# A decoder layer on one core: the first set's shift rows sent between the query transfers, and ten context steps in other slots

## The edit

Of half 1's spread, the transfers of keys stay where they are behind the store, but the lines of ones and zeros now come ahead of them. The twelve query transfers are split into six (terms 0 to 2) and six (terms 3 to 5); between the two stand the shift rows of set 0 and the load of context chunk 7. The context steps 12 to 21 move from slots 12, 14, ... 30 to slots 13, 15, 17, 18, ... 24: so the norm of chunk 3 stays in slot 18, the key, value, turn and norm steps that stood in slots 20, 22, 24, 26 stand in 19, 20, 21, 22, and the key and value of chunk 5 go from 28 and 30 to 23 and 24. All later steps keep their slots.

```diff
-        def fill_queries(eng, k, done, h, pairs=slice(0, NP)):
+        def fill_queries(eng, k, done, h, pairs=slice(0, NP), terms=slice(0, TERMS)):
...
-            for i, part_no in enumerate(QPART):
+            for i, part_no in list(enumerate(QPART))[terms]:
...
-        CHUNK_SLOTS = list(range(12)) + list(range(12, 32, 2)) + [d for d in range(32, 56) if d % 8 != 7] + list(range(56, 63)) + [67]
+        CHUNK_SLOTS = list(range(12)) + [13, 15] + list(range(17, 25)) + [d for d in range(32, 56) if d % 8 != 7] + list(range(56, 63)) + [67]
...
             store_parts(1)
-            spread_parts(1, slice(0, NP))
             sp.wait_ge(s["lines_stored"], 32)
             sp.wait_ge(s["keys_copied"], SPREAD_PAIRS)
             for slot in range(2):
...
+            sp.wait_ge(ks_stored[1], 32)
+            fill_keys(sp, KS[:, :, halves[1]], ks_dram[:, :, :, halves[1]], ks_spread[1])
+            sp.wait_ge(q_stored[1], 16)
+            fill_queries(sp, 0, q_spread[1], 1, terms=slice(0, 3))
             shift_rows(0)
-            for c in range(7, 10):
+            load_chunk(7)
+            fill_queries(sp, 0, q_spread[1], 1, terms=slice(3, TERMS))
+            for c in range(8, 10):
                 load_chunk(c)
```

## What the kernel has to compute

```python
x = x + self_attention(layernorm(x))        # causal softmax(q k^T / sqrt(8)) v, keys and values from a latent
x = x + cross_attention(layernorm(x), ctx)  # softmax(q k^T / sqrt(8)) v over 6404 context rows
x = x + ffn(layernorm(x))                   # o = qdq(silu(gate) * up); o @ w_down.T
...
```

## Where the time went without the edit

| | before |
|---|---|
| median of 3 runs | 995.34 us (992.42 to 999.51) |
| the profiled execution, its own time | 996.99 us |
| span of its profile | 995.2 us |
| mean granted TensorE clock, share of full | 0.947 |
| busy: TensorE / ScalarE / VectorE / GpSimd | 899.2 / 842.0 / 611.7 / 83.2 us |
| bytes moved by DMA | 37.39 MB, mean 38 GB/s |
| chain that ended last, by engine | ScalarE 52%, TensorE 21%, issue 18%, VectorE 8%, DMA 1% |

### One profiled run, no edit

The page is one execution under the profiler, slowest core; times in us unless marked ns, Lnnn a source line. Parts: engine busy times, 40 slices in busy tenths (PEclk is TensorE's granted clock), DMA queues, the critical chain, the costliest instruction groups (busy, mean ns, idle before and its releaser), DMA issues.

```text
span 995.2 us, 16227 instructions
## 1 busy us (share of the span) xinstructions
PE 899.2 (90%) x6293; PEld 229.0 (23%) x6305; DVE 611.7 (61%) x1046; ACT 842.0 (85%) x978; POOL 83.2 (8%) x100
## 2 busy tenths in 40 slices
PE   6968877999999999999999999999999999999704
PEld 3423441111111222221121122112111121221302
DVE  6644692222222300127999952999992799999597
ACT  4535635999999999999999999999999999999230
POOL 4624451000000000010000000000000000000000
PEclk8768996999999999999999999999999999999767
DMA  4542411101110000012011010111110101110000
GB/s 108 151 123 55 113 49 42 37 24 25 25 37 21 25 13 1 13 49 48 25 37 36 21 39 15 34 37 34 28 32 24 38 19 31 37 33 1 0 0 22
DMA packets 53787, 37.39 MB, mean 38 GB/s; under 512 B 10428, under 2 KB 52480, under 8 KB 53696
## 3 DMA queue, kind: packets, MB, share of 16 engines
q1 hardware_dynamic: 51000, 31.21, 12.4%
q0 software_dynamic: 1632, 4.92, 1.9%
q10 hardware_dynamic: 1072, 0.15, 0.1%
HBM read 28.31 MB, written 7.87 MB: 36 GB/s over the span
## 4 chain that ended last, share of the span: by engine, by line
ACT 52%; PE 21%; issue 18%; DVE 8%; DMA 1%; SPq 0%; POOL 0%; another core or an unknown queue 0%; DVEq 0%; ACTq 0%
ACT PR L839 48%; PE ps L1515 6%; PE ps L1728 2%; ACT PR L837 2%; PE ps L1492 2%; PE ps L1472 1%; PE ps L1495 1%; DVE col L1240 1%; DVE ps L1043 1%; PE ps L1390 1%; PE ps L1352 1%; ACT PR L795 1%; PE ps L1399 1%; DVE XN L896 1%; PE ps L1382 1%
## 5 line engine op out<-in xcount | busy, mean ns | idle before, releaser
L839 ACT ACTIVATE PR<-ps 128x1024 f32<-128x1024 f32 x760 | 698.9, 1250 | 4.5 <-PE ps L1728 4.2
L1515 PE MATMUL ps<-PR,VC 128*18 128x512 f32 x3040 | 401.1, 600 | 0.9 <-ACT PR L839 0.8
L1728 PE MATMUL ps<-QQ,KX 50*128 50x512 bf16 x1520 | 277.0, 386 | 17.2 <-ACT PR L839 3.7
L1728 PEld LDWEIGHTS ps<-QQ,KX 50*128 50x128 bf16 x1520 | 69.4, 93 | 396.4 <-ACT PR L839 368.1
L1043 DVE CUSTOM_DVE_ANT_0 ps<-ps,cmask 128x512 f32<-128x512 f32 (+3 forms) x128 | 60.9, 512 | 86.0 <-PE ps L1472 85.8
L1045 DVE TENSOR_REDUCE mx<-ps 128x1 f32<-128x512 f32 x64 | 42.7, 687 | 74.0 <-PE ps L1472 73.9
L1515 PEld LDWEIGHTS ps<-PR,VC 128*18 128x18 f32 x3040 | 51.0, 96 | 115.9 <-issue 97.6
L1161 DVE TENSOR_SCALAR KS<-ps 128x512 int32<-128x512 f32 x56 | 38.4, 685 | 35.4 <-PE ps L1745 35.4
L1472 PE MATMUL ps<-KS,QQ 48*128 48x512 bf16 (+1 forms) x192 | 49.9, 354 | 7.0 <-DVE mx L1043 3.0
L837 ACT ACTIVATE PR<-ps 128x1024 f32<-128x1024 f32 (+3 forms) x64 | 49.9, 973 | 4.5 <-PE ps L1495 4.5
L1161 DVE TENSOR_SCALAR C<-ps 128x512 int32<-128x512 f32 x56 | 38.3, 685 | 22.6 <-PE ps L1745 22.6
(11 more groups left out here) (196 smaller groups left out, 834.6 us busy)
## 6 DMA issues: line engine op xcount, KB each, us to landing
KX<-ctx_k_parts SPq DMA_DIRECT2D x128, 72.0 KB
KX<-ctx_k_parts SPq DMA_DIRECT2D x128, 48.0 KB
ctx_k_parts<-cpart POOLq DMA_DIRECT2D x24, 192.0 KB, 3.1
C<-in_ctx SPq DMA_DIRECT2D x12, 256.0 KB, 3.1
KX<-ctx_k_parts SPq DMA_DIRECT2D x128, 24.0 KB
q_parts<-part SPq DMA_DIRECT2D x4, 384.0 KB, 2.8
QQ<-q_parts SPq DMA_DIRECT2D x24, 64.0 KB
self_k_parts<-kpart SPq DMA_DIRECT2D x4, 192.0 KB, 3.4
```

The source lines that it names most:

```text
L839: act.activation(PR[:, at, :, :], ps[:, b:b + 2, :], ACT.Exp, bias=BIAS0, scale=NATURAL).then_inc(s["x_exp"], 1)
L1515: last = mm(ps[32 * c:32 * c + 18, bank, lo:HALF], window, rows[c // 2][:, c % 2, lo:HALF], start=start and e == 0, stop=bool(stop and e = ...
L1728: last = mm(ps[:, b + a, :], KX[head_rows(a), j % 3, 2 * e + k, at:at + P], QQ[head_rows(a), qb, 4 * hb + 2 * e + k, :], start=True, stop= ...
```

## A guess before measuring

Ahead of the long loop TensorE sets the order, with unit 0 waiting for the shift rows. An earlier unit 0 (3.6 to 4.6 us) and slots 24 to 30 (1 to 2) gave about 5.5: 995.3 - 5.5 = 989.8 us, range 984 to 995.

## Measured

Change in run time: -1.5%.

After the change the kernel takes 981.1 us (four runs, 980.57 to 987.55) beside 997.23 us for four runs of before (992.42 to 999.51): a ratio of 0.9852, interval 0.9813 to 0.9892. That is 14.8 us by the ratio, where 5.5 had been forecast. The base is now four runs, so its median is 997.23 us and not the 995.34 us of three. The profiled execution took 980.57 us, with a span of 978.7 us and a mean granted clock of 0.965 (before 0.947).

What follows compares the result with a forecast made beforehand.

Steps and rivals of the forecast that it cites:

- The start of unit 0: Slot 22, ahead of the long loop: unit 0 starts at 60.3 to 61.3 us instead of 64.89, gaining 3.6 to 4.6 us.
- The second half of the queries, sent later: Query transfers of half 1: the second half lands some 4 us later, but is first used in slot 36, tens of microseconds on.
- the 4 us are a gain by themselves: Between unit 0 and the long loop no DMA ends a wait of the chain, so the 3.6 to 4.6 us should be kept.
- Slots 24 to 30 would give 1 to 2 us: These slots lose four context steps, where TensorE is busy 23.68 of 29 us at a granted clock of 0.73: 1 to 2 us.
- What the steps do there: Slots 24 to 30: four context steps were counted as lost from this stretch, for 1 to 2 us.
- The way to a slower kernel: Dense steps stall TensorE on GpSimd's squares and ScalarE's copies at clock 0.50: 997.5 us; slower by over 1% had chance 0.03.

## Review

### Why the prediction was right in direction and far too small

The gain is 14.8 us where 5.5 had been forecast; a gain of over 1% had been given a chance of 0.15. The main cause of the difference is TensorE's clock, which the forecast took as given. Before the change the clock stood at 0.50 (1.2 GHz) from 60 to 80 us; after it, at 1.00 (2.4 GHz). What the clock alone can give was measured without moving a context step: with SyncE's new order alone the kernel took 995.56 us (ratio 0.9994), and with sixteen useless products of zeros added to it in slots 14 to 21, where TensorE had little to do, 987.52 us (0.9917). That is 0.77%, about half of the 1.48% measured, for nothing but activity; its one run with a mean clock of only 0.948 took 995.82 us, no less than the kernel before at that clock (995.21 to 999.95 us).

The other half goes by what the forecast did price, the wait for the shift rows (the negated maxima that unit 0, the first unit of self attention in slot 22, needs) and the moved steps. The one run after the change whose mean clock was as low as 0.951 took 987.55 us, where eleven runs of the kernel before at 0.950 to 0.953 took 991.17 to 997.29 us. Neither half of the change gives its part alone: the order took 995.56 us (0.9994), the ten context steps 990.89 us (0.9950), both together 981.1 us (0.9852). The split into halves is an estimate from these runs.

The stretch from unit 0 to slot 34 (where the shift rows of the second set are issued) shows the clock's price, in one profile of each kernel. The last column is what TensorE idles there ahead of units until ScalarE has taken an exponential:

| kernel | context steps | mean granted clock in the stretch | its length, us | idle, us |
|---|---|---|---|---|
| order alone, zeros in slots 14 to 21 | old slots | 0.60 | 29.8 | 4.1 |
| before | old slots | 0.71 | 26.7 | 4.7 |
| order alone | old slots | 0.78 | 25.0 | 4.6 |
| before, zeros in slots 14 to 21 and ahead of unit 0 | old slots | 0.93 | 23.2 | 5.0 |
| context steps alone | new slots | 0.83 | 22.0 | 2.2 |
| context steps alone, zeros in the wait | new slots | 1.00 | 19.1 | 2.2 |
| after the change | new slots | 1.00 | 19.1 | 2.2 |

- **The start of unit 0: right.** It was forecast that the shift rows would be ready 5.2 us after their issue, that the dense steps would fill the old wait of 3.51 us, and that unit 0 would come 3.6 to 4.6 us sooner. Counted from the copy of the turned maxima it came 10.2 us later before and 6.1 after, 4.1 sooner.
- **The second half of the queries, sent later: right.** It was forecast that nothing would wait for it. From the issue of the second set's shift rows to that of the long loop's first keys both profiles take 15.3 us.
- **That the 4 us are a gain by themselves: wrong.** The order alone removed the wait in the trace of its fastest run and gave nothing in the median. With the old, thin slots the clock had fallen by 55 us, ahead of unit 0, and stayed at 0.50 to 70 us. By the table an early unit 0 at the lower clock can cost the stretch as much as the wait had (29.8 us instead of 26.7); that this is what happens in the median run is not shown.
- **Slots 24 to 30 would give 1 to 2 us: the step that failed.** The forecast took the clock of 0.73 in the 29 us from 65 us on as given, put its change at nothing, and priced only the moved steps. The stretch went from 26.7 to 19.1 us, 7.6 less. With the old slots it took 23.2 us at a clock of 0.93, so at least 3.5 of the 7.6 us are the clock and at most 4.1 the steps. By the four rows with old slots a microsecond at the lower level costs some 0.3 us, so these slots at 1.00 would take about 22.2 us (an estimate): 4.5 us for the clock and 3.1 for the steps.
- **What the steps do there was also misjudged.** Of the four that the forecast counted out, only a turn (0.66 us at the upper clock) and a norm (0.38 us) left the stretch. The key and value of chunk 5 moved to behind units 0 and 1, where TensorE idled: 2.2 us of idle are left in each kernel with the new slots, and 4.1 to 5.0 in each with the old.
- **The way to a slower kernel: not met.** It had the dense steps stall TensorE on GpSimd's squares while the clock stayed low. The squares ended at 58.72 us and the norm product ran at 58.82; there was no stall. The clock was low, from 53.5 to 56.5 us, but came back ahead of unit 0.
- **The range, 984 to 995 us, missed** because one sum was made for one clock. Changes at the chain's front were treated as pieces to add; the two halves here are worth 0.56% apart and 1.48% together.

Why the halves need each other can be read from the profiles, as an argument. The new slots do not keep the clock up: it fell between 50 and 56 us in all three kernels that have them. It came back among the denser steps after the change (1.00 from 57 us) and with the context steps alone (1.00 from 58 us), where the wait for the shift rows, 3.96 us, then lost it again (0.50 from 61 us); the new order takes that wait away. When it comes back is not settled by density: with zeros in the wait TensorE was busy 5.00 of 5.00 us from 60 to 65 us at 0.50.

The Trainium skill, "TensorE: Matmul & The Clock Gate", section "HAM oscillation — how this bites in real kernels", says that a wait for a DMA between short stretches of products throttles TensorE again, so that the next stretch starts cold. If such a wait were the only cause here, the order alone would have been enough. This case agrees only in part: with the context steps moved alone the clock did fall in the wait of 3.96 us, but with the order alone, and no such wait, it was at 0.50 from 55 us on, behind slots where the products stood thin between VectorE's reductions.

What stays open: how the time splits behind the stretch. 3.2 us of the 16.5 between the two profiles come behind the first keys of the long loop: 1.0 by the loop's first product (162.7 us before, 148.4 after), 1.4 by its last (917.3 and 901.6), 0.8 behind it. The clock was at 0.50 from 164 to 168 us before, at the loop's start, and at 1.00 from 148 us on after; that this is the 1.4 us is not tested. Another 1.7 us of the 16.5 lie ahead of unit 0's maxima, in a part whose clock differs from run to run, and are not counted as the change's.

### What to carry to other kernels

Where a stretch of small pieces on TensorE shows a granted clock between its two levels, look at when it falls and rises, and price a change there at both. Two changes that each leave one gap may be worth little apart and much together, so a half that measures as no gain is not to be dropped before it has been tried with the other. A burst of useless products is a cheap test of the clock, but only where TensorE is idle in any case: sixteen of them in the wait ran partly at the lower clock, took 4.54 us, and gave back what the clock brought (991.53 us with them, 990.89 without). And before a moved piece of work is priced, count what really leaves the stretch.

### What was not expected of the hardware

The clock differs from run to run in a part that none of these changes touches. From 28 to 36 us the mean granted clock was 0.50 in the profile of before and in two others, and 0.85 to 0.90 in the other four; the turned maxima of set 0 were copied at 54.72, 56.28 and 56.19 us in the first three and between 52.40 and 53.46 us in the others (behind the first slots that the kernels change, too). And one kernel, the order with zeros, ran from 984.15 to 995.82 us as its mean clock went from 0.965 to 0.948; the kernel after the change itself ran from 980.57 to 987.55 us at 0.965 and 0.951. Of this kernel's front a single run says little within 10 us.
